# Self-attention: scores in three single PSUM banks with one exponent instruction a head; the ring of maxima, rows and outputs with four banks

## What was changed

The eight PSUM banks are dealt out anew: before, four for scores (two pairs), one for the output and three for the ring; after, three for scores, one for the output and four for the ring. A score product now waits for the exponent three products before it, signals by itself, and ScalarE's exponent goes over one head (up to 128x512) instead of two, 640 instructions instead of 320. GpSimd's mask still goes over two heads. The estimate in `weave` follows the same units and has some costs changed, so the fixed order of the three engines' work is another one. The arithmetic is the same.

```diff
@@ -447,7 +447,8 @@
 
 
 
-    RING = 3
+    RING = 4
+    SCORES = 3
     SLOTS = 4
     SWITCH = 150
     AFTER = 4
@@ -471,7 +472,7 @@
     def weave(self):
 
         pe = dve = act = 0.0
-        bank_free, pair_free, slot_free = [0.0] * self.RING, [0.0] * 2, [0.0] * self.SLOTS
+        bank_free, score_free = [0.0] * self.RING, [0.0] * self.SCORES
         rows_ready, exp_end, value_end, copied = {}, {}, {}, {}
         maxima = [("max", u) for u in range(len(self.tiles))]
         score, value, ring_n, column = 0, 0, 0, False
@@ -489,7 +490,7 @@
             return end
 
         while maxima or due or outs or ocopies or value < len(self.steps):
-            if ocopies and (act <= max(pe, value_end[self.last_step[ocopies[0]]]) or score // 2 > self.last_step[ocopies[0]] + 2):
+            if ocopies and (act <= max(pe, value_end[self.last_step[ocopies[0]]]) or score // HG > self.last_step[ocopies[0]] + 2):
                 act = copy_out()
             head = None
             if due and (due[0][0] <= 0 or not maxima):
@@ -499,21 +500,21 @@
             elif maxima:
                 head = maxima[0]
             choices = []
-            if score < 2 * len(self.steps):
-                k, pair = score // 2, score % 2
+            if score < HG * len(self.steps):
+                k = score // HG
                 ci = self.steps[k][0]
                 if ci in rows_ready and k <= value + self.SLOTS - 1:
-                    choices.append((max(pe, pair_free[pair], rows_ready[ci]), 1, "score"))
+                    choices.append((max(pe, score_free[score % self.SCORES], rows_ready[ci]), 1, "score"))
             if head:
                 ready = max(pe, bank_free[ring_n % self.RING])
                 if head[0] == "out":
                     ready = max(ready, copied[head[1]])
                 choices.append((ready, 0, "ring"))
-            if value < len(self.steps) and (value, 1) in exp_end:
+            if value < len(self.steps) and (value, HG - 1) in exp_end:
                 ci, kb, off = self.steps[value]
                 before = copied.get(ci - 1, 0.0) if kb == 0 else 0.0
                 if not (kb == 0 and ci >= 1 and ci - 1 not in copied):
-                    choices.append((max(pe, exp_end[value, 1], before), 2, "value"))
+                    choices.append((max(pe, exp_end[value, HG - 1], before), 2, "value"))
             if not choices:
                 act = copy_out()
                 continue
@@ -523,15 +524,15 @@
                 column = not column
                 pe += self.SWITCH
             if kind == "score":
-                k, pair = score // 2, score % 2
+                k, h = score // HG, score % HG
                 ci, kb, off = self.steps[k]
-                self.order.append(("score", k, pair))
-                pe += 20 + (CH - off) * 0.46
+                self.order.append(("score", k, h))
                 done = value_end.get(k - self.SLOTS, 0.0)
-                act = max(act, pe + 60, done) + 200 + 1.667 * (CH - off)
-                pair_free[pair] = act + 60
-                masked = 900 if kb >= BPC * self.chunks[ci][1] else 100
-                exp_end[k, pair] = act + masked
+                act = max(act, pe + 300 + 0.46 * (CH - off), done) + 100 + 0.833 * (CH - off)
+                pe += 20 + (CH - off) * 0.3
+                score_free[score % self.SCORES] = act + 150
+                masked = 900 if kb >= BPC * self.chunks[ci][1] else 200
+                exp_end[k, h] = act + masked
                 score += 1
             elif kind == "value":
                 ci, kb, off = self.steps[value]
@@ -551,8 +552,9 @@
                 else:
                     maxima.pop(0)
                 self.order.append(head)
-                pe += 20 + 0.35 * self.tiles[head[1]][3] if head[0] == "max" else 150 if head[0] == "rows" else 450
-                dve = max(dve, pe + 60) + ring_cost(head)
+                wide = self.tiles[head[1]][3] if head[0] == "max" else P
+                dve = max(dve, pe + 300 + 0.46 * wide) + ring_cost(head)
+                pe += 20 + 0.3 * wide if head[0] == "max" else 150 if head[0] == "rows" else 450
                 bank_free[ring_n % self.RING] = dve + 60
                 ring_n += 1
                 if head[0] == "rows":
@@ -591,7 +593,7 @@
         nrow = ph.sb("nrow", [2 * NU, 2, P], F32R)
         ident, future, junk = keep["ident"], ph.sb("future", [P, CH]), ph.sb("junk", [P, 2, CH], BF16)
         banks = ph.ps("banks", [P, 8, CH])
-        S, O, RING = 0, 4, (5, 6, 7)
+        S, O, RING = 0, 3, (4, 5, 6, 7)
 
         future_in, blank, ring_ready, ring_read, nm_high, nm_top, nm_split, \
             s_ready, exp_done, masked, pv_done, o_copied, rden_ready = map(ph.sem, (
@@ -635,7 +637,7 @@
                 if not diagonal_step(k):
                     continue
                 for pair in range(2):
-                    pool.wait_ge(exp_done, 2 * k + pair + 1)
+                    pool.wait_ge(exp_done, HG * k + 2 * pair + 2)
                     own = prob[:, k % plan.SLOTS, 2 * pair:2 * pair + 2, off:off + P]
                     pool.affine_select(out=own, in_=own, pattern=[[0, 2], [1, P]], compare_op=ALU.is_ge, fill=0.0,
                                        base=0, channel_multiplier=-1).then_inc(masked, 1)
@@ -659,25 +661,24 @@
                     last = pe.transpose(banks[:, bank, j * P:(j + 1) * P], osb[:, ci % 2, j * P:(j + 1) * P], ident[:, :])
                 return last
 
-            def scores(k, pair):
+            def scores(k, h):
                 ci, kb, off = steps[k]
                 g, qc = chunks[ci]
-                if kb == 0 and pair == 0:
+                n = HG * k + h
+                if kb == 0 and h == 0:
                     pe.wait_ge(nm_in[ci % 2], (ci // 2 + 1) * ROWS_IN)
-                if k >= 1:
-                    pe.wait_ge(exp_done, 2 * (k - 1) + pair + 1)
-                for h in (2 * pair, 2 * pair + 1):
-                    rows = rows_of(h, MROWS)
-                    last = pe.matmul(banks[:, S + h, off:CH], kst[rows, at(key(g, h, kb * P), P)],
-                                     qst[rows, at(query(g, h, qc * CH + off), CH - off)], start=True, stop=True)
-                last.then_inc(s_ready, 1)
+                if n >= plan.SCORES:
+                    pe.wait_ge(exp_done, n - plan.SCORES + 1)
+                rows = rows_of(h, MROWS)
+                pe.matmul(banks[:, S + n % plan.SCORES, off:CH], kst[rows, at(key(g, h, kb * P), P)],
+                          qst[rows, at(query(g, h, qc * CH + off), CH - off)], start=True, stop=True).then_inc(s_ready, 1)
 
             def values(k):
                 ci, kb, off = steps[k]
                 g, qc = chunks[ci]
                 if kb == 0 and ci >= 1:
                     pe.wait_ge(o_copied, ci)
-                pe.wait_ge(exp_done, 2 * (k + 1))
+                pe.wait_ge(exp_done, HG * (k + 1))
                 if diagonal_step(k):
                     pe.wait_ge(masked, masks_to[k + 1])
                 for h in range(HG):
@@ -704,13 +705,13 @@
 
         @block.scalar
         def _(act):
-            def exponent(k, pair):
+            def exponent(k, h):
                 ci, kb, off = steps[k]
-                if k >= plan.SLOTS and pair == 0:
+                n = HG * k + h
+                if k >= plan.SLOTS and h == 0:
                     act.wait_ge(pv_done, k - plan.SLOTS + 1)
-                act.wait_ge(s_ready, 2 * k + pair + 1)
-                heads = slice(2 * pair, 2 * pair + 2)
-                act.activation(prob[:, k % plan.SLOTS, heads, off:CH], banks[:, 2 * pair:2 * pair + 2, off:CH], ACT.Exp,
+                act.wait_ge(s_ready, n + 1)
+                act.activation(prob[:, k % plan.SLOTS, h, off:CH], banks[:, S + n % plan.SCORES, off:CH], ACT.Exp,
                                scale=SCALE).then_inc(exp_done, 1)
 
             def copy_output(ci):
```

## What the kernel has to compute

```python
x = x + attn(layernorm(x))          # then the cross-attention, then the experts
# attn, H = 16 heads, D = 16, T = 2048
att = einsum('bhqd,bhkd->bhqk', q, k) * D ** -0.5
att = where(causal, att, -inf)
att = softmax(att, axis=-1)
out = einsum('bhqk,bhkd->bhqd', att, v)
out = out.reshape(B, T, C) @ w_out.T + b_out
```

## The kernel as it stood

| what | value |
|---|---|
| median of 3 runs | 1213.73 us (1211.17 to 1217.68) |
| the profiled execution's own time | 1218.63 us |
| its span | 1216.8 us |
| PE, DVE, ACT, POOL busy over the span | 1084.0, 783.6, 674.7, 261.3 us |
| exponents (L713) | x320, 270.5 us busy, 166.7 us idle before them |
| maxima (L735, L739) | x384, 242.3 us busy; x256, 113.6 us busy |
| TensorE: maxima L649, scores L671, values L685 | 219.3, 148.0, 153.9 us busy |

### Profiler output for the unedited kernel

The page is one execution under the profiler, slowest core; times in us unless marked ns, Lnnn a source line. Parts: engine busy times, 40 slices in busy tenths (PEclk is TensorE's granted clock), DMA queues, the critical chain, the costliest instruction groups (busy, mean ns, idle before and its releaser), DMA issues. The chain is left out here.

```text
span 1216.8 us, 18378 instructions
## 1 busy us (share of the span) xinstructions
PE 1084.0 (89%) x6617; PEld 630.9 (52%) x6617; DVE 783.6 (64%) x1814; ACT 674.7 (55%) x828; POOL 261.3 (21%) x297
## 2 busy tenths in 40 slices
PE   6889999999999999864799999797549999999997
PEld 4654443444444344354699999695433344343443
DVE  5669898888888888259555565475953344344443
ACT  4641476667766677643233333223137888878884
POOL 0001010011111111344400000215503443444443
PEclk9876699999999999887799999896559999999998
DMA  3000000000000000041100000004455455546542
GB/s 106 1 9 1 1 1 1 2 2 2 2 1 2 1 3 2 2 137 57 46 0 0 0 0 0 11 1 114 99 128 124 105 115 126 125 104 147 113 105 69
DMA packets 24619, 56.71 MB, mean 47 GB/s; under 512 B 4990, under 2 KB 15870, under 8 KB 20350
## 3 DMA queue, kind: packets, MB, share of 16 engines
q1 hardware_dynamic: 24544, 55.74, 18.7%
HBM read 46.02 MB, written 3.15 MB: 40 GB/s over the span
## 5 line engine op out<-in xcount | busy, mean ns | idle before, releaser
L713 ACT ACTIVATE att_prob<-att_banks 128x1024 f32<-128x1024 f32 (+3 forms) x320 | 270.5, 897 | 166.7 <-PE att_banks L671 165.5
L1667 ACT ACTIVATE ffn_hid<-ffn_banks 128x1024 f32<-128x1024 f32 x256 | 243.0, 1028 | 52.0 <-PE ffn_banks L1620 52.0
L735 DVE TENSOR_REDUCE att_pmax<-att_banks 128x1 f32<-128x512 f32 x384 | 242.3, 683 | 26.8 <-PE att_banks L649 25.7
L649 PE MATMUL att_banks<-keep_kst,keep_qst 62*128 62x512 f32 (+3 forms) x640 | 219.3, 482 | 10.9 <-DVE att_pmax L739 3.6
L649 PEld LDWEIGHTS att_banks<-keep_kst,keep_qst 62*128 62x128 f32 x640 | 102.2, 198 | 178.6 <-DVE att_pmax L735 106.5
L1681 DVE SCALAR_TENSOR_TENSOR keep_v<-ffn_banks,keep_b,keep_attn 128x512 f32<-128x512 f32 x128 | 96.1, 751 | 147.6 <-PE ffn_banks L1628 128.1
L1611 POOL TENSOR_TENSOR keep_v<-keep_v 128x512 f32<-128x512 f32 x96 | 123.4, 1286 | 211.7 <-DVE keep_v L1681 207.1
L1620 PE MATMUL ffn_banks<-keep_stack,keep_w 98*128 98x512 f32 x512 | 154.1, 424 | 9.9 <-ACT ffn_hid L1667 6.7
L685 PE MATMUL att_banks<-att_prob,keep_vh 128*32 128x512 f32 (+3 forms) x1280 | 153.9, 555 | 0.1
L671 PE MATMUL att_banks<-keep_qst,keep_kst 64*128 64x512 f32 (+3 forms) x640 | 148.0, 404 | 5.5 <-ACT att_prob L713 5.4
L640 POOL TENSOR_SCALAR_AFFINE_SELECT att_prob<-att_prob 128x256 f32<-128x256 f32 x128 | 51.3, 406 | 459.1 <-ACT att_prob L713 457.8
(11 more groups left out here) (225 smaller groups left out, 1566.8 us busy)
## 6 DMA issues: line engine op xcount, KB each, us to landing
keep_attn<-scratch_gates SPq DMA_DIRECT2D x128, 256.0 KB, 4.7
keep_stack<-route_th SPq DMA_DIRECT2D x32, 128.0 KB, 2.4
keep_attn<-in_x SPq DMA_DIRECT2D x4, 512.0 KB, 7.7
keep_x<-in_x SPq DMA_DIRECT2D x4, 512.0 KB, 7.6
keep_stack<-route_tl SPq DMA_DIRECT2D x16, 128.0 KB, 2.3
out<-keep_x SPq DMA_DIRECT2D x4, 512.0 KB, 6.3
keep_wf<-in_ctx SPq DMA_DIRECT2D x1, 1664.0 KB, 7.2
keep_wf<-in_ctxT SPq DMA_DIRECT2D x1, 1602.0 KB, 9.9
```

Of the source, the lines that this page charges most:

```text
L649: return pe.matmul(banks[:, bank, 0:width], qst[rows, at(query(g, h, qb * P), P)], kst[rows, at(key(g, h, c * CH), width)], start=True, st ...
L713: act.activation(prob[:, k % plan.SLOTS, heads, off:CH], banks[:, 2 * pair:2 * pair + 2, off:CH], ACT.Exp, scale=SCALE).then_inc(exp_done, 1)
L735: return dve.tensor_reduce(out, banks[:, bank, 0:width], AX.X, ALU.max)
L1667: act.activation(hid[:, first:first + len(own), :], banks[:, A + UB * (j % AS):A + UB * (j % AS) + len(own), :], ACT.Gelu).then_inc(gelu_d ...
```

## Timing with the edit

New time over old: 1.0451, so slower.

The changed kernel took 1266.63 us (median of four, 1261.01 to 1271.72), the kernel before beside it 1213.45 us: 4.5% slower, ratio 1.0451 with a 95% interval of 1.0426 to 1.0475. The forecast was 1198 us. The profiled execution took 1271.72 us, its span is 1270.0 us.

A forecast was written before the change was run, and what follows sets the result against it. The prediction took VectorE to bound the middle of the self-attention and summed 1213.7 - 19 (VectorE's waits) + 3 (after the last maximum) = 1198 us, range 1181 to 1214.

The forecast's parts named there:

- VectorE sets the pace: Middle of the self-attention: VectorE is the bound, busy 87.6 and 87.0 of two 100 us stretches; only its idle time can go.
- A fourth ring bank takes half of 37.8 us of VectorE's waits, 19 us, on the path.: Attention, 120 to 480 us: a fourth ring bank removes about half of VectorE's 37.8 us of waits, 19 us less.
- One exponent a head costs up to 35 us of ScalarE, mostly off the path.: ScalarE in full steps: at most 2.16 us instead of 1.94, up to 35 us over 160 steps, mostly off the path.
- Three score banks are a shorter queue: 3 us on the path, behind the last maximum only.: After the last maximum, from 480 us on, where ScalarE and TensorE alternate: 3 us more on the path.
- The way to the other side: Each attention step: ScalarE starves, TensorE blocks maxima, 0.13 us more over 160 steps, about 1234 us; slower had chance 0.14.

## Afterwards

### Why the prediction was wrong

**The main cause.** The change takes the fourth bank from the scores, and with it the score stream falls behind the stream of maxima. With the banks dealt out as before (four for scores, three for the ring) and everything else of the change kept, the kernel took 1210.7 us instead of 1266.6, against 1213.4 us of the kernel before beside it. A step has four heads; with three banks its fourth score must wait for the first exponent of its own step, with four banks only for an exponent of the step before.

**How it reaches the end.** The builder's estimate, which writes TensorE's fixed order, knows this wait. It puts a maximum where a ring bank is free and no score bank is, and also wherever both could start at the same time. So the maxima run ahead, and 46.5 of the 160 steps are left when the last maximum is issued, where 13.5 were left before. From the last maximum's start to the last output's start it was 583.6 - 471.2 = 112.4 us, before 525.3 - 494.6 = 30.7 us. The difference, 81.7 us, less the 23.4 us by which the maxima ended earlier, is the 58.3 us by which the attention ended later. Two parts can be told apart. With the same three score banks, but scores placed ahead of maxima in ties, the kernel took 1231.0 us; so about 36 of the 53 us are this order's (it leaves 20.25 steps instead of 46.5), and the other 17.6 us (1231.0 - 1213.4) remained with the best order tried for three banks. With four score banks and the same preference for maxima the kernel was no slower than before (the 1210.7 us above). The steps left are not the whole account: with three score banks and the old order, which leaves 13.5, the kernel took 1292.8 us.

**"VectorE sets the pace", 87 us busy in 100.** Right for the middle of the kernel before, wrong as the bound of the change. The attention ends when the later of two streams ends. The diff writes a new order, and I didn't count in it how many steps are left behind the last maximum. VectorE was busier in the middle (94.95 of 100 us) and the kernel slower.

**A fourth ring bank takes half of 37.8 us of VectorE's waits, 19 us, on the path.** The direction was right, the size was not: over the attention, waits for maxima fell from 25.7 + 16.0 = 41.7 us to 12.7 + 16.5 = 29.2 us, by 12.5 us. The maxima ended 23.4 us sooner, so part of that is not waiting: up to there VectorE was busy for 348.0 us instead of 357.4 and had dealt with 8 turned outputs instead of 12. That the gain was on the path was wrong: waits for turned outputs rose from 33.5 to 113.2 us, as these two rows show, of before and of after.

```profile
DVE att_rden L769 <- PE att_banks L659: 33.5, 15, 8.1
```

```profile
DVE att_rden L770 <- PE att_banks L661: 113.2, 12, 17.6
```

With the fourth ring bank left unused (and the order that the estimate writes for that) the changed kernel took 1258.6 us, 8 us less than with it, and waits for maxima were 22.6 + 17.8 = 40.4 us.

**One exponent a head costs up to 35 us of ScalarE, mostly off the path.** Right. The exponents' busy time rose by 296.7 - 270.5 = 26.2 us, and with one exponent a head but four score banks and the old order the kernel took 1214.8 us, ratio 1.0015 (0.9989 to 1.0041). Four exponents of 512 in a row took 2.06 us in one place and 2.16 us in another, where two of 1024 had taken 1.94 us. The Trainium skill, ScalarE: Activation LUTs, section What ACT_TABLE_LOAD costs, gives 186 ns + 0.833 ns an element for an activation with immediate scale and bias, and an overlap of about 93 ns for two in a row; by that, as an estimate, one of 512 takes 613 ns and four in a row 2.17 us. The trace agrees with a mean of 604 ns for one, and with 2.06 and 2.16 us for four.

**Three score banks are a shorter queue: 3 us on the path, behind the last maximum only.** This was the step that failed, and with it the sum. With the banks dealt out as before the changed kernel took 55.9 us less (1266.6 - 1210.7), where I had put 3. I compared the banks with ScalarE's speed (three exponents, about 1.5 us) and not with the step. I also put the end of the maxima at 480 us; in the trace before, the last one starts at 494.6. Here a queue shorter than the group of four puts a wait for ScalarE inside the step. In the old order with three score banks and four for the ring (1292.8 us), a score's weight load stood 0.98 us for the exponent of its own step, and the weight loads for scores waited 123.2 us for exponents in all. The same order with four score banks and three for the ring took 1214.8 us, and they waited 11.9 us: in that order, moving one bank is worth 78 us. The Trainium skill, Perfetto Trace Analysis, section Matmuls, says that independent matmul groups should rotate through different PSUM banks so that the evacuation of one overlaps the next group's products. The run of 1292.8 us agrees: with three banks for four heads, the fourth score has no free bank until an exponent is through, and its weight load stood those 0.98 us.

**The way to the other side** was named as ScalarE starving and TensorE blocking the maxima in its fixed order, at 0.13 us a step, 1234 us, and any slower outcome had a chance of only 0.14. That is what the run with three score banks and the old order shows, at nearly four times the price: (1292.8 - 1213.7) / 160 = 0.49 us a step. The changed kernel avoids much of the blocking by placing maxima into the gaps (its weight loads for scores waited 50.0 us for exponents instead of 123.2), and pays for it at the end.

### What to carry to other kernels

Where two streams share an engine in a fixed order, count in the order itself how much of each is left when the other ends; the share of busy time in the middle doesn't show it. Compare a queue of buffers with the group that one step needs, and not only with the speed of the engine that drains it: here a step has four heads, and a fourth score bank was worth far more than a fourth bank in the ring. When banks are dealt out anew, the preference in the scheduler has to be looked at again: a tie-break with which the kernel was no slower than before with four score banks cost 36 us with three.

### What was not expected of the hardware

TensorE's granted clock fell in the changed kernel, to 0.85 and 0.89 between 300 and 480 us, where it had been 0.98 and 1.00. In detail, in the trace after:

```profile
280.00:290.00 10.00, 10.00 (x62) 4.18 (x62) 9.83 (x28) 7.38 (x15) 0.00 (x0) 1.00 0.00 1
290.00:300.00 10.00, 8.75 (x52) 3.82 (x52) 9.88 (x25) 5.98 (x13) 0.00 (x0) 1.00 0.01 2
300.00:305.00 5.00, 4.85 (x21) 1.94 (x18) 2.72 (x8) 2.50 (x5) 0.00 (x0) 0.52 0.01 3
305.00:310.00 5.00, 5.00 (x23) 2.19 (x19) 3.17 (x9) 2.26 (x5) 0.00 (x0) 0.50 0.00 0
```

From 300 to 310 us TensorE ran at half clock (the 1.2 GHz level), after a stretch in which it was busy for 8.75 of 10 us. Eight value products took 1.94 us there, where they had taken 1.07 us, and VectorE was busy for only 2.72 + 3.17 of 10 us. So part of the loss can be the clock's; how many of the 53 us was not separated. An upper estimate from the mean clocks over the attention: before it was 0.93 over 440.7 us, after 0.88 over 499.0 us, so the clock withheld 0.07 x 440.7 = 31 us before and 0.12 x 499.0 = 60 us after, 29 us more, if TensorE had been on the path throughout. The mean clock was lower in the slower runs: with the banks dealt out as before the changed kernel (1210.7 us) had 0.93 again, with three score banks and scores ahead of maxima (1231.0 us) it had 0.90, and the kernel before in the changed order (1299.3 us) 0.91. The clock alone doesn't explain the loss: the run with three score banks in the old order had 1.00, 1.00 and 0.98 in the stretches from 200 to 480 us and was slower still. Over the four executions of the changed kernel the mean clock went from 0.899 to 0.909 as the time went from 1271.7 to 1261.0 us; the kernel before had 0.915 in its profiled execution.
